# The seam between two layers reordered, and the raw pairs of the last batch shifted by one half step

## The edit

Layer 0's pipeline ends at step 33 instead of 36. What steps 34 to 36 did is written out behind it, in another order for each engine, and the work on the last tile (turn, affine, store) goes into half steps 0 and 1 of batch 0. Two runs of six filling products become one of two. The second value projection of batch 0 moves from half step 1 to 2. The transfers of the first group's shift rows are issued in steps 32 and 33 instead of behind the pipeline. A dummy exponential is put behind the copies of the projections. The moved bodies (`norm_act`, `turn_pe` and so on) are taken into functions of their own, unchanged.

In the last batch no raw pair is computed in half step 5, and each later one comes one half step later (the last in 21, not 20). For groups 2 and 3 of that batch two of the eight shift transfers are issued by ScalarE, in half steps 14 and 22.

```diff
-        STEPS = B * T + STORE
+        STEPS = B * T + 2
-        DRAIN_FILL = 6
+        DRAIN_FILL = 2
@@ before_sp @@
+            elif n >= B * T:
+                shift_part_sp(sp, 0, 0, n - B * T)
@@ raw_of @@
+            if b == B - 1:
+                n = h + AHEAD - (1 if h > LAST_PAUSE else 0)       # LAST_PAUSE = 5
+                return raw_at(b, n) if h != LAST_PAUSE and n < RAWS * G else None
@@ new @@
+        def shift_part_sp(sp, b, g, part):
+            sp.wait_ge(shift_turned, b * G + (g + 1))
+            for i in range(P // 32):
+                shift_dma(sp, b, g, part, i)
+        def shift_act(act, b, g):
+            act.wait_ge(shift_turned, b * G + (g + 1))
+            for i in range(P // 64, P // 32):
+                shift_dma(act, b, g, 1, i)
@@ plan, batch 0 @@
-                table[1] = [("v", 1)]
+                table[2] = [("v", 1)]
@@ pe_batch @@
+                if not ffn and h == 1:
+                    pe.wait_ge(pair_free[1], credited(pair_free[1], 2))
                 excursion_pe(pe, b, h, ffn, following)
                 if not ffn and h == 1:
+                    turn_pe(pe, B * T - 1)
+                if not ffn and h == 2:
                     pe.wait_ge(xa_done, credited(xa_done, B * T))
@@ act_batch @@
+                if not following and h in (14, 22):
+                    shift_act(act, b, h // 8 + 1)
-                if h == 1 or (h == 2 and not ffn):
-                    v_act(act, b, h - 1, u + at["v"][h - 1])
+                if h == 1 and not ffn:
+                    affine_act(act, B * T - 1)
+                if h == 1:
+                    v_act(act, b, 0, u + at["v"][0])
+                if h == 1 and not ffn:
+                    spill_act(act, B * T - 1)
+                if h == 3 and not ffn:
+                    v_act(act, b, 1, u + at["v"][1])
@@ dve_batch @@
+                if not ffn and h == 0:
+                    rows_dve(dve, B * T - 1)
@@ sp_batch @@
-            shift_sp(sp, b, 2)
+            shift_sp(sp, b, 2, P // 32 if following else P // 64)
-            shift_sp(sp, b, 3)
+            shift_sp(sp, b, 3, P // 32 if following else P // 64)
@@ sp_before @@
-            shift_sp(sp, 0, 0)
@@ act_before @@
+            m = B * T - 1
+            act.wait_ge(stacked[0], STACK)
+            qk_act(act, 1, 0, 1, HALF_BANK[0], True)
+            norm_act(act, m - 1)
+            qk_act(act, 1, 1, 1, HALF_BANK[1], True)
+            nc.scalar.activation(exp_junk[:], minus_half[:, 0:1], ACT.Exp)
+            affine_act(act, m - 2)
+            spill_act(act, m - 2)
+            affine_act(act, m - 1)
+            norm_act(act, m)
+            spill_act(act, m - 1)
@@ pe_before @@
+            m = B * T - 1
             pe.wait_ge(gelu_done, credited(gelu_done, 2 * B * T))
             pe.wait_ge(h_done, credited(h_done, 2 * B * T))
-            pe.wait_ge(pair_free[1], credited(pair_free[1], 2))
-            pe.wait_ge(x1_done, credited(x1_done, B * T))
+            for w in range(2):
+                qk_pe(pe, 0, 1, w, 1, HALF_BANK[w])
+            for half in (1, 0):
+                raw_pe(pe, *raw_at(0, AHEAD_FIRST - 1), half)
+            turn_pe(pe, m - 2)
+            drain_fill_pe(pe)
+            down_pe(pe, m)
+            turn_pe(pe, m - 1)
@@ dve_before @@
+            m = B * T - 1
+            qk_dve(dve, 1, 0, 2, HALF_BANK[0], True)
+            mean2_dve(dve, m - 1)
+            maximum_dve(dve, *raw_at(0, AHEAD_FIRST - 1))
+            rows_dve(dve, m - 1)
+            residual_dve(dve, m)
+            qk_dve(dve, 1, 1, 2, HALF_BANK[1], True)
+            dve.wait_ge(x1_done, credited(x1_done, m + 1))
             nc.vector.memset(o_bank[:], 0.0)
+            mean2_dve(dve, m)
```

More of the change, by code:

```diff
@@ L100, in cond_seq_kernel @@
         split = sb(ctx, "split", [P, 8, S], f32r, side="right")
+        exp_junk = sb(ctx, "exp_junk", [P, 1], side="right")
         rowmax = sb(ctx, "rowmax", [P, J * T])
@@ L292, in load_tile, with norm_act, affine_act @@
                     .then_inc(xt_loaded[n % (T + 1)], 16)
+        def norm_act(act, m):
+            act.wait_ge(x1_done, credited(x1_done, m + 1))
+            act.wait_ge(ms2_done, credited(ms2_done, m))
+            act.dma_start(x1_dram[m // T, m % T, :, :], x1t[:, m % T, :]).then_inc(x1_stored[m % T], 16)
+            nc.scalar.activation(square_junk2[:], x1t[:, m % T, :], ACT.Square, accum_out=ss2[:]) \
+                .then_inc(square2_done, 1)
+        def affine_act(act, m):
+            b = m // T
+            act.wait_ge(par_ready, 2)
+            act.wait_ge(xn_transposed, credited(xn_transposed, m + 1))
+            if m >= 2:
+                act.wait_ge(xa_stored[m % 2], credited(xa_stored[m % 2], m // 2 * 16))
+            for k in range(KD):
+                last = nc.scalar.activation(xa[:, m % 2, k, :], xn_bank[:, k * P:(k + 1) * P], ACT.Identity,
+                                            scale=par[:, b, AGAM + k:AGAM + k + 1],
+                                            bias=par[:, b, ABET + k:ABET + k + 1])
+            last.then_inc(xa_done, 1)
@@ new lines, in spill_act, with norm_pool, down_pe @@
+        def spill_act(act, m):
+            act.wait_ge(xa_done, credited(xa_done, m + 1))
+            act.dma_start(xa_dram[m // T, m % T, :, :, :], xa[:, m % 2, :, :]).then_inc(xa_stored[m % 2], 16)
+        def norm_pool(pool, m):
+            if m > 0:
+                pool.wait_ge(xn_done, m)
+            pool.wait_ge(ms2_done, credited(ms2_done, m + 1))
+            nc.gpsimd.tensor_tensor(rstd2[:], ms2[:], minus_half[:, 0:1], ALU.pow).then_inc(rstd2_done, 1)
+        def down_pe(pe, m):
+            pe.wait_ge(q_turned[m % 2], (m // 2 + 1) * 16)
+            if m == 0:
+                pe.wait_ge(down_steps, 6)
+            pe.wait_ge(x1_done, credited(x1_done, m))
+            for k in range(KF):
+                last = nc.tensor.matmul(down_bank[:, 0:D], qT[:, m % 2, k, :], down_q[:, k, :],
+                                        start=(k == 0), stop=(k == KF - 1))
+            last.then_inc(down_done, 1)
@@ new lines, in turn_pe, with residual_dve @@
+        def turn_pe(pe, m):
+            pe.wait_ge(xn_done, m + 1)
+            pe.wait_ge(xa_done, credited(xa_done, m))
+            for k in range(KD):
+                last = nc.tensor.transpose(xn_bank[:, k * P:(k + 1) * P], xn[:, k * P:(k + 1) * P], ident[:])
+            last.then_inc(xn_transposed, 1)
+        def residual_dve(dve, m):
+            nc.vector.tensor_tensor(dequant[:, m % 2:m % 2 + 1], clipped[:, m % 4:m % 4 + 1], wdeq[:], ALU.mult) \
+                .then_inc(dequant_done, 1)
+            dve.wait_ge(dequant_done, m + 1)
+            dve.wait_ge(down_done, credited(down_done, m + 1))
+            if m >= T:
+                dve.wait_ge(x1_stored[m % T], credited(x1_stored[m % T], m // T * 16))
+            nc.vector.scalar_tensor_tensor(x1t[:, m % T, :], down_bank[:, 0:D], dequant[:, m % 2:m % 2 + 1],
+                                           xt[:, m % (T + 1), :], ALU.mult, ALU.add).then_inc(x1_done, 1)
@@ new lines, in mean2_dve, with rows_dve @@
+        def mean2_dve(dve, m):
+            dve.wait_ge(square2_done, m + 1)
+            dve.wait_ge(rstd2_done, credited(rstd2_done, m))
+            nc.vector.tensor_scalar(ms2[:], ss2[:], 1.0 / D, EPS, ALU.mult, ALU.add).then_inc(ms2_done, 1)
+        def rows_dve(dve, m):
+            dve.wait_ge(rstd2_done, credited(rstd2_done, m + 1))
+            dve.wait_ge(xn_transposed, credited(xn_transposed, m))
+            nc.vector.tensor_scalar(xn[:], x1t[:, m % T, :], rstd2[:], None, ALU.mult).then_inc(xn_done, 1)
@@ L302, in act_tile @@
             if live(n, NORM):
[L303 to L308, removed]
+                norm_act(act, n - NORM)
             if live(n, UP) and n > 1:
@@ L326, in act_tile @@
             if live(n, STORE):
[L327 to L337, removed]
+                affine_act(act, n - STORE)
             if live(n, UP):
@@ L342, in act_tile @@
             if live(n, STORE):
-                m = n - STORE
-                act.wait_ge(xa_done, credited(xa_done, m + 1))
-                act.dma_start(xa_dram[m // T, m % T, :, :, :], xa[:, m % 2, :, :]).then_inc(xa_stored[m % 2], 16)
+                spill_act(act, n - STORE)
         def pool_tile(pool, n):
@@ L359, in pool_tile @@
             if live(n, NORM):
[L360 to L364, removed]
+                norm_pool(pool, n - NORM)
         def pe_tile(pe, n):
@@ L394, in pe_tile @@
             if live(n, DOWN):
[L395 to L403, removed]
-            if live(n, STORE):
[L405 to L410, removed]
+                down_pe(pe, n - DOWN)
+            if live(n, STORE):
+                turn_pe(pe, n - STORE)
             if live(n, UP) and n != 3:
@@ L439, in dve_tile @@
             if live(n, DOWN):
[L440 to L448, removed]
+                residual_dve(dve, n - DOWN)
             if live(n, NORM):
```

(46 more changed lines are left out.)

## The computation

```python
# layer 0
scale = cond @ norm_w.T + 1.0
h = x * (scale * rsqrt(mean(x*x) + EPS))
val, gate = split(h @ up_w.T)
h = val * gelu(gate)                      # 1024 wide
y = quantised(h) @ ternary(down_w).T + x  # 8-bit rows, ternary weights
# layer 1
xa = gamma(t) * rmsnorm(y) + beta(t)
q, k, v = split_heads(xa @ Wq.T), ...     # 16 heads of 16
x = y + alpha(t) * (softmax(q k' / 4) v) @ Wo.T
x = x + f_alpha(t) * swiglu(ada_rmsnorm(x))   # hidden width 1024
```

## Where the time went without the edit

| | us |
|---|---|
| median of 3 runs | 979.76 (979.04 to 980.85) |
| the profiled execution | 982.03, span 980.2 |

### Profiler output for the unedited kernel

One profiled execution on the slowest core, in us unless ns is written; L12 is line 12 of the kernel. 1 busy time (PEld: TensorE's weight loads), 2 busy tenths in 40 slices (PEclk: granted clock), 3 DMA queues, 4 the chain that ended last, 5 costly groups with the idle time before them and its releaser, 6 DMA issues.

```text
span 980.2 us, 15648 instructions
## 1 busy us (share of the span) xinstructions
PE 957.7 (98%) x5401; PEld 602.0 (61%) x5401; DVE 722.4 (74%) x1215; ACT 553.2 (56%) x1161; POOL 273.8 (28%) x262
## 2 busy tenths in 40 slices
PE   5999999999899999999999999999999999999998
PEld 4777777777544555655665565556556655655587
DVE  4888888999688777678677767866776777678353
ACT  5466555544466756466556647554764665466632
POOL 1265423222101223122313222231322133134242
PEclk9999999999999999999999999999999999999999
DMA  9645557444430131123022302302230212020000
GB/s 290 153 120 125 142 128 159 104 104 97 108 120 3 66 97 29 50 93 71 2 88 56 71 21 96 93 5 74 68 72 12 76 51 55 33 87 7 1 28 23
DMA packets 93742, 75.45 MB, mean 77 GB/s; under 512 B 44880, under 2 KB 79768, under 8 KB 93664
## 3 DMA queue, kind: packets, MB, share of 16 engines
q1 hardware_dynamic: 81952, 61.92, 23.5%
q10 hardware_dynamic: 11712, 12.53, 5.1%
HBM read 27.73 MB, written 12.61 MB: 41 GB/s over the span
## 4 chain that ended last, share of the span: by engine, by line
PE 89%; DVE 5%; issue 2%; SPq 1%; ACT 1%; DMA 1%; POOL 0%; ACTq 0%; DVEq 0%; POOLq 0%
PE bank L1277 20%; PE bank L374 14%; PE bank L1052 13%; PE bank L1033 12%; PE bank L1321 9%; PE raw_pair L963 5%; PE bank L870 5%; PE bank L929 2%; PE bank L1115 2%; PE bank L401 2%; DVE amax L461 2%; PE bank L1425 1%; DVE h L432 1%; PE bank L409 1%; PE bank L1211 1%
## 5 line engine op out<-in xcount | busy, mean ns | idle before, releaser
L1041 ACT ACTIVATE probs<-bank 128x512 f32<-128x512 f32 x512 | 277.6, 598 | 171.1 <-PE bank L1033 171.1
L996 DVE TENSOR_REDUCE rowmax<-raw_pair 128x2 f32<-128x1024 f32 x225 | 275.0, 1222 | 115.5 <-PE raw_pair L963 114.5
L374 PE MATMUL bank<-up_w,xs_part 128*128 128x512 f32 x768 | 192.5, 404 | 4.3 <-POOL xs_part L352 4.3
L1033 PE MATMUL bank<-q_stack,k_stack 50*128 50x512 f32 x480 | 174.4, 448 | 0.6 <-ACT probs L1041 0.6
L374 PEld LDWEIGHTS bank<-up_w,xs_part 128*128 128x128 f32 x768 | 143.5, 192 | 38.2 <-POOL xs_part L352 5.1
L963 PE MATMUL raw_pair<-k_stack,q_stack 48*128 48x512 f32 x440 | 156.4, 448 | 0.4 <-DVE rowmax L996 0.3
L1307 POOL TENSOR_TENSOR hid<-scratch,hid 128x512 fp32r<-128x512 f32 x64 | 82.5, 1289 | 198.5 <-ACT hid L1303 198.5
L1052 PE MATMUL bank<-probs,v_ext 128*17 128x512 f32 x1024 | 134.8, 598 | 0.5
L1033 PEld LDWEIGHTS bank<-q_stack,k_stack 50*128 50x128 f32 x480 | 70.7, 185 | 77.0 <-issue 46.3
L1321 PEld LDWEIGHTS bank<-out_w,hid 128*128 128x128 f32 x672 | 81.4, 188 | 30.0 <-issue 30.0
L1321 PE MATMUL bank<-out_w,hid 128*128 128x256 f32 x672 | 92.0, 287 | 0.0
(11 more groups left out here) (195 smaller groups left out, 1368.3 us busy)
## 6 DMA issues: line engine op xcount, KB each, us to landing
q_stack<-split SPq DMA_DIRECT2D x48, 128.0 KB, 2.9
q_stack<-hid SPq DMA_DIRECT2D x42, 128.0 KB, 2.9
k_stack<-hid SPq DMA_DIRECT2D x42, 128.0 KB, 2.9
xk<-xT SPq DMA_DIRECT2D x32, 128.0 KB, 3.0
xt<-x_tok SPq DMA_DIRECT2D x32, 128.0 KB, 2.8
x_spill<-x1t ACTq DMA_DIRECT2D x32, 128.0 KB, 2.7
xa_spill<-xa ACTq DMA_DIRECT2D x32, 128.0 KB, 2.4
x_in<-xa_spill SPq DMA_DIRECT2D x8, 512.0 KB, 5.4
```

The costliest lines, as they stand in the source:

```text
L374: last = nc.tensor.matmul(bank[j][:], xs_part[a][:, m % 2, k, :], up_w[w][:, k, col + j * W:col + (j + 1) * W], start=(i == 0), stop=(i == ...
L996: nc.vector.reduce_max(rowmax[:, e:e + RAWS + 1:RAWS], raw_pair[:], AX.X).then_inc(raw_read, 1)
L1033: nc.tensor.matmul(score_bank[c % 3][:], k_rows[rows, slot, kt * P:(kt + 1) * P], q_rows[rows, slot, :], start=True, stop=True).then_inc(s ...
L1041: nc.scalar.activation(probs[:, (kt % 2) * J + j, :], score_bank[c % 3][:], ACT.Exp).then_inc(exp_done, 1)
```

## Expected

TensorE was taken to bound the kernel nearly everywhere except between the two layers. The sum was 979.8 - 2.9 (between the layers) - 0.2 (last batch) = 976.7 us, range 974.8 to 979.0 us.

## On the chip

About level: a run takes 0.42% less time than it did.

| | before | after |
|---|---|---|
| median, us (8 runs each) | 980.07 (978.79 to 982.94) | 975.88 (974.92 to 980.7) |
| ratio | | 0.9958, 95% interval 0.9941 to 0.9975 |
| profiled execution, us | 982.03, span 980.2 | 976.65, span 974.9 |

The kernel became 0.42% faster, 4.2 us by the medians. Executions of either kernel fall into two groups about 2 us apart by their mean granted clock; at a clock of 0.998 alone, the change has 974.97 (median of 4) and the kernel before, in 17 further executions, 979.15 (median of 5), 4.2 us as well.

The account below looks back on a forecast made before the run.

Parts of the forecast that it names:

- serial rounds: Between the layers: two rounds of residual, normalise, turn, affine, taken out with twelve filling products; the last round moves into batch 0.
- ScalarE orders the start: Start of batch 0: ScalarE's work from 252.05 sets the first exponentials, near 257.0 where it was 262.31.
- ScalarE's sum: Start of batch 0: copy about 0.6 us, table load 1.28, two affines 0.81 each, square about 0.6, small waits.
- 2.9 us for the seam: Between the layers: batch 1's query projection starts at about 264.5 instead of 267.36, a gain that stays.
- the giving back: Batch 0: values step (1.05 us) and second value projection (1.69), a half step later, precede scores and batch 1's query projection.
- the two pairs of exponentials, the third affine and the copy: ScalarE in batch 0, behind the exponentials' start: 2.2, 0.81 and 0.6 us, taking it from near 257.0 to 261.0.
- the start of the exponentials: ScalarE behind layer 0's last projection: from 252.05 to near 257.0.
- the stretch behind the copy: TensorE in batch 0, from 261.0 to batch 1's query projection at about 264.5.
- The pause: Last batch: removes a raw pair that waited for the maximum until 868.46; next values step about 0.8 us sooner.
- the later shift rows: Last batch: they leave a half step later, so each of two groups may come 0.2 to 0.5 us late.
- the moved pair: Last batch: the raw pair moved by the pause costs 0.24 us later.
- The strongest way to the other side: Behind the drain: two filling products per gap lower TensorE's clock, late shifts cost a microsecond each; 982 us; chance of slower 0.07.

## Review

### Why the prediction was right

The forecast was 976.7 us, from 3.1 us of gain, nearly all at the seam between the layers; the change took 975.88 us.

**Main cause: the written-out seam between the layers.** Before, the last tiles of layer 0 went through residual, normalisation, turn and affine one round after another with TensorE waiting, and batch 0 began only behind the last round. With the rounds interleaved and the last one moved into batch 0's first half steps, the stretch from the first projection behind layer 0 to the first projection for batch 1 (the seam) fell from 19.82 to 16.37 us. With this part of the change alone the stretch was 16.33 us and the kernel 0.9950 of before (0.9935 to 0.9965); with the other part alone it stayed at 19.86 us.

**What the prediction did not see in it.** It put the whole wait before down to serial rounds. The last tile's normalisation (`xn`) took 2.00 us there, where that of the tile ahead took 0.35, and it ran beside a memset of GpSimd:

```profile
255.14 0.35 DVE L477 TENSOR_SCALAR xn<-x1t,rstd 128x256 f32<-128x256 f32 x1 [0.73 <-POOL rstd L364]
...
257.08 1.80 POOL L1688 MEMSET hid<- 128x2048 f32 x1
257.17 2.00 DVE L477 TENSOR_SCALAR xn<-x1t,rstd 128x256 f32<-128x256 f32 x1 [0.73 <-POOL rstd L364]
```

The change's seam part also makes GpSimd wait for that normalisation before it sets this memory (the diff is cut; `norm_pool` is GpSimd's own step ahead of each normalisation):

```diff
@@ pool_before @@
-            pool.wait_ge(up_val_done, 2 * B * T)
+            norm_pool(pool, m)
+            pool.wait_ge(xn_done, m + 1)
             nc.gpsimd.memset(stacks_of(1, 0)[1].bitcast(f32), 1.0).then_inc(stack_ones, 1)
```

and in the kernel after the two no longer overlap:

```profile
256.69 0.34 DVE L360 TENSOR_SCALAR xn<-x1t,rstd 128x256 f32<-128x256 f32 x1
...
257.10 1.81 POOL L1744 MEMSET hid<- 128x2048 f32 x1 [0.84 <-DVE xn L360]
```

All three traces of the old order have 2.00 to 2.01 us for this step, all five of the new order 0.34 to 0.35. Before, the step stood in the chain of waits that ended last, so up to 1.65 us of the 3.45 may come from the overlap with the memset that is gone (an estimate, 2.00 - 0.35), and at least the remaining 1.8 us from the order of the steps. No run moved the memset alone, so that the seam part brings the gain is shown, but how it divides stays open.

**The step that ScalarE orders the start.** I added up its work behind the second projection (copy, table load, two affines and square, 4.1 us, and small waits) to 4.95 us up to the first exponential. Measured: from the projection's end at 250.69 to 255.46, 4.77 us, where it had been 10.26. It was 4.77 us too with the seam part alone and with four filling products put back, which moved the last down product by 0.9 us; so this chain, with its 0.64 us of waiting for the turn, does set the first exponential. The table load measured 1.28 us; the Trainium skill (ScalarE: Activation LUTs, "What ACT_TABLE_LOAD costs") gives about 1283 ns, and the trace agrees. The 1380 ns of draining that it adds to each switch don't appear here: the load at 251.34 began 0.02 us behind the end of the copy, and the exponential behind it ran at 252.63.

**What ScalarE's sum left out.** Behind the first pair of exponentials it was TensorE that set the pace, by 0.29 us: the second pair waited for scores that stood behind the value projection, and these stood behind a turn that had waited for an affine. With the table load moved off that affine's way the first exponential came 0.29 us later and the seam was not longer (16.27 us). The two paths are nearly tied, so the name "ScalarE sets it" was too simple, though the sum held.

**The term that was mis-sized.** I had 2.9 us for the seam; it was 3.45. The first exponential moved by 5.41 us against the first projection (14.77 to 9.36), and 1.96 us were given back before the next projection, mostly since the second value projection (1.61 us of the chain) now stands behind the first values step. I had foreseen the giving back. What I had too large were the two pairs of exponentials, the third affine and the copy: my own terms (2.2, 0.81 and 0.6) come to 3.6 us and measured 259.10 - 255.46 = 3.64, but I carried them as 4.0. That slip is most of the miss; the start of the exponentials (4.95 forecast, 4.77 measured) and the stretch behind the copy (3.5 and 3.37) are the rest. The forecast came this near without the slowed normalisation because it added up the new order from its own steps and took the old one as measured.

**The last batch.** The pause was to bring 0.8 us and the later shift rows to take most of it back; I counted 0.2 us, the best end of my own terms: 0.8 less 0.24 for the moved pair and twice 0.2 to 0.5 for late transfers gives from 0.16 us of gain to 0.44 of loss. Measured: 0.40 of gain, so the sign and the size were in part luck. The first values step behind the pause in the chain came 0.86 us sooner against the batch's start (874.04 - 852.22 = 21.82, and 868.21 - 847.25 = 20.96). It could not come sooner, because the scores of group 1 now waited 0.39 us for their own shift rows, a wait that I had not forecast, as the chain of the kernel after shows:

```profile
865.09 0.49 SPq L1027
865.58 0.04 issue
865.62 1.54 DMA q_stack<-shift_rows
867.16 0.14 issue
867.30 0.47 PE bank L1059
```

Of the 0.86 us, 0.46 came back later: the moved pair, and one wait of about 0.12 us at group 3 (the chain has no wait for transfers at group 2), not the 0.2 to 0.5 us for each of two groups that I had forecast. I had given six transfers 3.2 us to issue and 2 us to land; they took 3.56 and 3.66 us, and the last one 1.54 us to land. Two transfers issued by ScalarE are what keeps this gain: with all eight on SyncE the scores waited 0.37 and 0.83 us, and the last batch took 84.90 us, more than before the change.

**The strongest way to the other side**, a low clock behind the seam for want of filling products, didn't come, though the danger is real. (The change keeps two of the twelve, all in one gap, not two in each as I wrote.) The clock fell once in the seam before as after, and the stretches of the kernel after show where:

```profile
244.00:247.00 3.00, 1.11 (x5) 0.95 0.00 0
247.00:250.00 3.00, 3.00 (x9) 0.50 0.77 168
250.00:253.00 3.00, 2.84 (x17) 0.98 0.39 128
```

TensorE had waited 1.90 us for normalised rows and then did the two projections at the lower level, in 4.6 us instead of 2.99. From then on the longest wait of TensorE in the seam was 0.83 us. In the old order ten filling products fewer left TensorE idle for 3.33 us and brought a longer low stretch (0.56 in the idle 3 us, then 0.50 and 0.81), and the seam took 20.19 us. The Trainium skill (TensorE: Matmul & The Clock Gate, "What's actually happening") says that the low rate is the default and activity lifts it, which agrees with that run; the falls told at the end of this text came with TensorE busy or nearly so.

### What to carry to other kernels

Between two pipelined stages, write down each engine's short serial steps behind the last long product and place them so that no engine waits for a step whose turn comes later on another; the last element's steps can go into the first half steps of the next stage. Filling products in such a gap are free in time where the engine waits anyway, and they may hold the clock, so taking them out is no gain by itself. Look at the length of each short step on the path against its twin of the tile before: one that takes several times as long beside work of another engine (here 2.00 us against 0.35 beside a memset) is a candidate for moving that work, and a run that moves it alone should come before a reordering gets the credit. Where a consumer is moved later, count how long its small transfers take to issue: on one queue they go out one by one, and a second issuing engine can be what makes the move pay.

### What the runs showed of the hardware

A VectorE step that took 0.35 us alone took 2.00 us beside a memset of GpSimd that ran for 1.80 us. The row maxima that VectorE took from a bank beside the same memset in the kernel after kept their 0.68 to 0.69 us.

The small transfers left SyncE about every 0.54 us (0.49 to issue and 0.04 between; the longest took 0.71), and the last landed 1.54 us behind its issue, in group after group; in the last batch eight of them took 4.26 to 4.38 us and six 3.56 to 3.76.

Where in the seam the clock falls varies between executions of the new order without changing the seam: with the seam part alone the projections ran at full rate (1.63 and 1.52 us for six products each) and the clock fell over the values step and the second value projection instead:

```profile
256.01 1.59 PE L1078 MATMUL bank<-probs,v_ext 128*17 128x512 f32 x8 [0.43 <-ACT v_ext L944]
257.53 2.69 PE L937 MATMUL bank<-wv,xa_part 128*128 128x256 f32 x12
```

The seam was 16.33 us there and 16.37 with the fall in the projections. Why it fell there, with no gap of more than half a microsecond shown just ahead, stays open.

A second fall stands 30 to 40 us into some executions of either order (granted clock 0.83 over those ten microseconds in the profiles before and after, 1.00 in that of the seam part alone). It came with TensorE busy for 8.13 us of the ten before it, and for 10.00, and stayed away with 9.89. From the condition vectors to the first projection behind layer 0, profiled executions with it took 217.0 us (four traces) and those without it 215.4 to 215.6 (four traces). That is more than a third of what the change gained: for a difference of 0.4%, stretches of the trace and runs at equal clock said more than single times.
